# A first load cut in two, ten more filler matmuls behind the products of h, and new orders on four engines

## The chip, the cores and the metric

The kernel runs on all eight cores of one Trainium2 chip. Every core takes two of the sixteen sequences and the same weights, and no core speaks to another. The time is that of the slowest core, in microseconds (us) on the device; lower is better.

## What is computed

```
x = layernorm(x + attn(x)); x = layernorm(x + ffn(x))          # x: 16 x 256 x 256, float32
attn: t = depthwise 3-tap convolution of x over the tokens + conv_b
      u = x Wu' + bu;  v = x Wv' + bv;  h = relu(x Wg1' + bg1);  gates = sigmoid(h Wg2' + bg2)
      out = t + (cumsum(u*gates, tokens) * (v*gates)) Wu
ffn:  wq = ternary(w): groups of 64, scale = mean|w|, values -1, 0, 1 times scale
      hidden = silu(x gate') * (x up');  out = rms_norm(hidden) wq_proj'
```

## The kernel before

All engines run programs written out by hand, each in its own order, tied by semaphores. There are no loops over tiles: helpers with an index for the sequence (b, 0 or 1) and a token half (t) or a weight chunk (c or p) are called one after another, and the order of these calls is the schedule.

The SP queue issues two loads: `first` (x of sequence 0, Wg1, the small vectors, Wu and Wg2) and `later` (x of sequence 1 and Wv). The POOL queue issues six loads of ffn weights, which are cast to bfloat16 on the way. TensorE (PE) fills its time until `first` is there with 38 matmuls on constants (L680). Then it makes h (`h1_products`, L685), u (`u_products`, L698), the gates (`gate_products`, L692), the same for sequence 1, v, and with them the sums for the weight scales (L762) and the differences between scale and magnitude (L781, L784), which ScalarE (ACT) rounds into `w_rest` (`round_rest`, L281). VectorE (DVE) adds the taps of the convolution (`add_left_tap`, `add_right_tap`, L410 and L417), takes magnitudes of two weight chunks (`magnitudes`, L554), multiplies u with the gates (`gate_u`, L424, the tile `ugT`), sums along the tokens, multiplies with v, and turns each weight chunk into its ternary form by four operations: `mask` L386, `magnitude` L390, `keep` L395 and `give_sign` L400.

In the ffn, PE makes a pair of gate and up products (`gate_up`, L820, 16 matmuls), ACT the silu, DVE their product (`make_h`, L472) and a low part of it (`split_h`, L479). PE multiplies both parts with the projection (`down`, L836) and sums the squares (L849, L860, L868). What follows is a second norm with its root on POOL (L217), `normalize2` on DVE and four stores from the SP queue.

ACT's order at the start is `conv_middle(0)`, `relu_h1(0)`, `conv_middle(1)`, `tanh_gates(0)`, `bias_u(0)`. `conv_middle(1)` waits for `later`, and all behind it waits too. DVE's `gate_u(0)` stands behind `add_left_tap(1)`, `magnitudes(0)` and `add_right_tap(1)`, of which the first waits for `conv_middle(1)`.

Of the kernel before, what the change touches and what calls it, by code (L numbers as in the profile page):

```python
# [21 lines left out]
F32 = mybir.dt.float32  # L22
# [6 lines left out]
P = 128  # L29
NB = 2  # L30
L = 256
D = 256
R = 256
# [18 lines left out]
F_WU = F_SMALL + C_ALL  # L52
F_WG2 = F_WU + KD * R
FIRST = F_WG2 + P
STRIP = 32
# [6 lines left out]
STORE_ORDER = ((0, 0), (0, 1), (1, 0), (1, 1))  # L62
# [3 lines left out]
def build_program():  # L66
    nc = bass.Bass("TRN2", target_bir_lowering=False)  # L67
    d_first = nc.dram_tensor("first", [P, FIRST], F32, kind="ExternalInput").ap()
    d_later = nc.dram_tensor("later", [P, KD * L + KD * R], F32, kind="ExternalInput").ap()
# [3 lines left out]
    with ExitStack() as ctx:  # L73
# [16 lines left out]
        first, later = sb("first_sb", [P, FIRST]), sb("later_sb", [P, KD * L + KD * R])  # L90
        wg1T = first[:, F_WG1:F_SMALL].rearrange("p (k h) -> p k h", k=KD)
        small = first[:, F_SMALL:F_WU]
        wuT = first[:, F_WU:F_WG2].rearrange("p (k r) -> p k r", k=KD)
        wg2T = first[:, F_WG2:FIRST]
# [55 lines left out]
        x_in = [sem("first_in"), sem("later_in")]  # L150
        w_in = [sem(f"w_in{c}") for c in range(Q)]
# [33 lines left out]
        @block.sync  # L185
        def _(sp):
            sp.dma_start(first[:], d_first).then_inc(x_in[0], 16)
            sp.dma_start(later[:], d_later).then_inc(x_in[1], 16)
            for b, t in STORE_ORDER:
                sp.wait_ge(out_made[b][t], 1)  # L190
                sp.dma_start(d_out[:, b, t], out_tok[:, b, t]).then_inc(stored, 16)
            sp.wait_ge(stored, 16 * NB * TT)

        @block.gpsimd
        def _(pool):
            def load_weights(c):
# [41 lines left out]
            root_rms(0, 1)  # L238
            root_rms(1, 0)
            root_rms(1, 1)  # L240
            root2(0, 0)
            root2(0, 1)
            root2(1, 0)
            root2(1, 1)

        @block.scalar
        def _(act):
# [80 lines left out]
            magnitudes(4)  # L328
            round_rest(1)
            magnitudes(5)  # L330
# [4 lines left out]
            round_x1(0)  # L335
            round_rest(4)
            split_x1(0)
            round_rest(5)
            silu_gate(0, 0)
            normalize1(1, 0)  # L340
            normalize1(1, 1)
            silu_gate(0, 1)
            round_h(0, 0)
            square_h(0, 0)
            round_x1(1)
            square_h(0, 1)
            silu_gate(0, 2)
            round_h(0, 1)
            split_x1(1)
            silu_gate(0, 3)  # L350
            square_h(0, 2)
            square_h(0, 3)
            silu_gate(1, 0)
            round_h(0, 3)
            silu_gate(1, 1)
            square_h(1, 0)
            round_h(0, 2)
            round_h(1, 0)
            round_h(1, 1)
            silu_gate(1, 2)  # L360
            square_h(1, 1)
            round_h(1, 2)
            silu_gate(1, 3)
            square_h(1, 2)
# [4 lines left out]
        def _(dve):  # L369
# [198 lines left out]
            prepare_small()  # L568
            add_left_tap(0)
            negate_identity()  # L570
# [11 lines left out]
            running_sum(1)  # L582
            stats_y(0, 0)
            gate_sum(1)
            aggregate_y(0, 0)
            floor_rows(1)
            mask(0)
            magnitude(0)
# [3 lines left out]
            aggregate_y(0, 1)  # L592
            keep(0)
            add_eps1(0, 1)
            shift_y(0, 0)
            magnitude(1)
            times_v(1)
            shift_y(0, 1)
            floor_top()
            mask(2)  # L600
            floor_rows(2)
            stats_y(1, 0)
            magnitude(2)
            aggregate_y(1, 0)
            give_sign(0)
            add_eps1(1, 0)
            magnitude(3)
            mask(1)
            stats_y(1, 1)
            scale_eps()  # L610
            aggregate_y(1, 1)
            keep(1)
            keep(2)
            add_eps1(1, 1)
            give_sign(1)
            give_sign(2)
            shift_y(1, 0)
            make_h(0, 0)
            shift_y(1, 1)
            mask(3)  # L620
            mask(4)
            keep(3)
            make_h(0, 1)
            give_sign(3)
            magnitude(4)
            split_h(0, 0)
            make_h(0, 2)
            add_square(0, 1)
# [3 lines left out]
            split_h(0, 1)  # L632
            mask(5)
            make_h(1, 0)
            add_square(0, 2)
            make_h(1, 1)
            magnitude(5)
            add_square(0, 3)
            keep(5)
            split_h(0, 2)  # L640
            make_h(1, 2)
# [10 lines left out]
            split_h(1, 3)  # L652
            rms_under_root(1)
            stats_z(0, 0)
# [3 lines left out]
            add_eps2(0, 0)  # L658
            add_ffn(1, 0)
            aggregate_z(0, 1)  # L660
            stats_z(1, 0)
            add_eps2(0, 1)
            normalize2(0, 0)
            aggregate_z(1, 0)
            add_ffn(1, 1)
            add_eps2(1, 0)
            stats_z(1, 1)
            aggregate_z(1, 1)
            normalize2(0, 1)
            add_eps2(1, 1)  # L670
            normalize2(1, 0)
            normalize2(1, 1)

        @block.tensor
        def _(pe):
# [12 lines left out]
            def gate_products(b):  # L688
                pe.wait_ge(h1_relu, b + 1)
                for m in range(KR):  # L690
                    rows = slice(m * DH, (m + 1) * DH)
                    last = nc.tensor.matmul(ps_gate[b][m], wg2T[rows], h1[rows, b], start=True, stop=True)  # L692
                last.then_inc(gate_mm, 1)
# [8 lines left out]
            def u_products(b):  # L702
                pe.wait_ge(x_in[b], 16)
                products(ps_u[b], wuT, xT[b]).then_inc(u_mm, 1)
# [168 lines left out]
            warm_up(38)  # L873
            h1_products(0)
            u_products(0)
            gate_products(0)
            h1_products(1)
            u_products(1)
            conv_turned(0, 1)
            gate_products(1)  # L880
            scales_to_rows(0)
            conv_turned(0, 0)
            v_products(0)
            scale_less_abs(0)
            uv_products(0, 0)
            scales_to_rows(1)
            scale_less_abs(1)
            conv_turned(1, 0)
            uv_products(0, 1)
            turn_top()  # L890
            scale_less_abs(2)
            v_products(1)
            spread_top()
            scales_to_rows(2)
            scale_less_abs(3)
            uv_products(1, 0)
# [3 lines left out]
            conv_turned(1, 1)  # L900
            uv_products(1, 1)
# [3 lines left out]
            turn_x1(1)  # L905
            gate_up(0, 2)
            less_hi(1)
            gate_up(0, 3)
            gate_up(1, 0)
            gate_up(1, 1)  # L910
            down(0, 0, 1)
            down(0, 0, 0)
            down(0, 1, 1)
            gate_up(1, 2)
            gate_up(1, 3)
            down(0, 1, 0)
            square_sums(0)
            down(1, 0, 0)
            down(0, 2, 0)
            down(0, 2, 1)  # L920
            down(0, 3, 0)
            down(0, 3, 1)
            square_sums_but_last(1)
            square_sums_last(1)
            down(1, 1, 0)
            down(1, 2, 0)
            down(1, 3, 0)
            down(1, 0, 1)
            down(1, 1, 1)
            down(1, 2, 1)  # L930
            down(1, 3, 1)
# [38 lines left out]
```

## Time and profile before

| | |
|---|---|
| runs | 66.28, 70.6 and 71.0 us, median 70.6 |
| profiled execution | 66.44 us, span of its slowest core 64.6 us |
| spans of the eight cores | 59.9 to 64.6 us |
| busy on the slowest core | PE 55.3, DVE 50.3, ACT 34.9, POOL 14.5 us |

The span goes from the first to the last instruction of a core; 1.84 us of the profiled execution's time lie outside it. PE's busy time contains overlapping ends of matmuls, so that 85% there is not a limit. Four cores end at about 60 us and four at about 64.5 us though all run the same program, and so the cores have to be read one beside another.

### The profile page before, as it was taken

What the parts mean: (1) busy time and instruction counts of PE and PEld (TensorE: products, weight loads), DVE (VectorE), ACT (ScalarE), POOL (GpSimd) and SP (SyncE); (2) the same over time, 40 slices, a digit from 0 to 9 for tenths busy, and PEclk for the clock granted to TensorE, in tenths of its full rate; (3) what the DMA queues carried; (4) which work ended last, traced back from release to release, by engine and by line L of the source; (5) the groups of instructions that cost most, each with busy time, mean ns of one, the idle gap of its engine ahead of it and who ended that gap; (6) DMA issues with size and microseconds to landing.
All of it is one profiled execution on the core that took longest, in us unless ns stands there. A gap on an engine that the chain in (4) does not pass through costs nothing.

```text
span 64.6 us, 1337 instructions; the slowest of 8 cores (59.9 to 64.6 us)
## 1 busy us (share of the span) xinstructions
PE 55.3 (85%) x376; PEld 41.7 (65%) x376; DVE 50.3 (78%) x125; ACT 34.9 (54%) x58; POOL 14.5 (22%) x27
## 2 busy tenths in 40 slices
PE   3992599999989999999979899999999899997000
PEld 3991587684915657555658777888888698675000
DVE  1400158939988999999999999999999999955930
ACT  3500366476969588488276997697966324000000
POOL 4898000000000034414050000000000380633330
PEclk9999999999999999999999999999999999559955
DMA  0589999999800000000000000000000000001142
GB/s 0 134 235 257 166 164 142 158 166 174 148 5 15 0 0 0 0 0 0 0 5 10 0 0 0 0 0 0 0 0 5 10 0 0 0 0 38 43 160 84
DMA packets 1734, 3.42 MB, mean 53 GB/s; under 512 B 192, under 2 KB 704, under 8 KB 1728
## 3 DMA queue, kind: packets, MB, share of 16 engines
q0 software_dynamic: 864, 1.57, 16.5%
q1 hardware_dynamic: 864, 1.78, 9.9%
q8 instruction: 3, 0.05, 0.3%
q14 instruction: 3, 0.02, 0.1%
HBM read 4.40 MB, written 0.52 MB: 76 GB/s over the span
## 4 chain that ended last, share of the span: by engine, by line
PE 42%; DVE 26%; issue 16%; DMA 9%; POOLq 1%; DVEq 1%
PE bank L698 12%; DMA first_sb<-first 9%; PE bank L836 9%; PE bank L685 5%; PE bank L732 4%; DVE w_q L400 4%; DVE hT_lo L479 4%; DVE w_mag L390 3%; DVE sq_sum L488 3%; PE rest_banks L784 2%; DVE w_keep L395 2%; PE bank L692 2%; DVE w_keep L386 2%; DVE hT L472 2%; PE bank L868 2%
## 5 line engine op out<-in xcount | busy, mean ns | idle before, releaser
L836 PE MATMUL bank<-w_q,hT_hi 128*128 128x256 bf16 x32 | 8.9, 309 | 0.3 <-DVE hT_lo L479 0.3
L836 PE MATMUL bank<-w_q,hT_lo 128*128 128x256 bf16 x32 | 8.9, 310 | 0.0
L207 POOL TENSOR_TENSOR rstd<-veps,minus_half 128x1 f32<-128x1 f32 x4 | 3.2, 804 | 22.9 <-DVE veps L458 22.9
L281 ACT ACTIVATE w_rest<-rest_banks 128x1024 bf16<-128x1024 f32 x6 | 6.1, 1022 | 2.9 <-PE rest_banks L784 2.9
L212 POOL TENSOR_TENSOR rms_inv<-rms_base,minus_half 128x1 f32<-128x1 f32 x4 | 3.0, 775 | 19.3 <-DVE rms_base L510 19.3
L313 ACT ACTIVATE sq<-hT 128x512 f32<-128x512 f32 x8 | 5.0, 624 | 2.6 <-DVE hT L472 2.6
L479 DVE TENSOR_TENSOR hT_lo<-hT,hT_hi 128x512 f16<-128x512 f32 x8 | 5.3, 682 | 0.0
L308 ACT ACTIVATE hT_hi<-hT 128x512 f16<-128x512 f32 x8 | 4.8, 620 | 0.8 <-DVE hT L472 0.8
L680 PE MATMUL bank<-const-bfloat16-1.0 128*128 128x128 bf16 x38 | 4.2, 310 | 1.1 <-PEq L67 1.1
L820 PE MATMUL rest_banks<-x1T_hi,w_q 128*128 128x256 f16 x32 | 4.8, 272 | 0.3 <-DVE w_q L400 0.3
L820 PE MATMUL bank<-x1T_lo,w_q 128*128 128x256 f16 x32 | 4.8, 273 | 0.0
L820 PE MATMUL rest_banks<-x1T_lo,w_q 128*128 128x256 f16 x32 | 4.8, 273 | 0.0
L820 PE MATMUL bank<-x1T_hi,w_q 128*128 128x256 f16 x32 | 4.8, 272 | 0.0
L680 PEld LDWEIGHTS bank<-const-bfloat16-1.0 128*128 128x128 bf16 x38 | 4.0, 145 | 1.1 <-issue 1.1
L836 PEld LDWEIGHTS bank<-w_q,hT_hi 128*128 128x128 f16 x32 | 3.7, 116 | 1.3 <-issue 0.5
L732 PE MATMUL bank<-first_sb,goT 128*128 128x256 f32 x16 | 4.2, 384 | 0.3 <-DVE goT L445 0.3
L276 ACT ACTIVATE w_abs<-w_bf 128x1024 bf16<-128x1024 bf16 x4 | 4.1, 1051 | 0.0
L390 DVE TENSOR_TENSOR w_mag<-w_abs,w_rest 128x1024 bf16<-128x1024 bf16 x6 | 4.1, 679 | 0.0
L836 PEld LDWEIGHTS bank<-w_q,hT_lo 128*128 128x128 f16 x32 | 3.6, 111 | 0.7
L386 DVE TENSOR_TENSOR w_keep<-w_rest,w_abs 128x1024 bf16<-128x1024 bf16 x6 | 4.0, 684 | 0.0
L400 DVE SCALAR_TENSOR_TENSOR w_q<-w_bf,w_keep 128x512 uint32<-128x512 uint32 x6 | 4.0, 678 | 0.0
L395 DVE TENSOR_TENSOR w_keep<-w_mag,w_keep 128x1024 bf16<-128x1024 bf16 x6 | 4.0, 678 | 0.0
(107 smaller groups left out, 122.6 us busy)
## 6 DMA issues: line engine op xcount, KB each, us to landing
w_bf<-wffn POOLq DMA_DIRECT2D x6, 256.0 KB, 10.9
first_sb<-first SPq DMA_DIRECT2D x1, 711.5 KB, 5.9
later_sb<-later SPq DMA_DIRECT2D x1, 512.0 KB, 7.7
out<-out_tok SPq DMA_DIRECT2D x4, 128.0 KB, 1.8
```

The lines of the kernel that those rows point to most:

```text
L281: nc.scalar.activation(w_rest[:, c], rest_banks.rearrange("p s n -> p (s n)"), ACT.Copy).then_inc(w_rest_made, 1)
L313: nc.scalar.activation(sq[:, b, p], hT[:, b, p], ACT.Square).then_inc(sq_made[g], 1)
L386: nc.vector.tensor_tensor(w_keep[:, c], w_rest[:, c], w_abs[:, c], ALU.is_lt).then_inc(w_parts_made[c], 1)
L390: nc.vector.tensor_tensor(w_mag[:, c], w_abs[:, c], w_rest[:, c], ALU.add).then_inc(w_parts_made[c], 1)
L395: nc.vector.tensor_tensor(w_keep[:, c], w_mag[:, c], w_keep[:, c], ALU.mult).then_inc(w_kept_made[c], 1)
L400: nc.vector.scalar_tensor_tensor(w_q[:, c].bitcast(U32), w_bf[:, c].bitcast(U32), 0x80008000, w_keep[:, c].bitcast(U32), ALU.bitwise_and, ...
L479: nc.vector.tensor_tensor(hT_lo[:, b, p], halves(hT[:, b, p]), hT_hi[:, b, p], ALU.subtract).then_inc(h_lo[g], 1)
L680: nc.tensor.matmul(banks[5][:, 0:P], ones, ones, start=True, stop=True)
L698: last = nc.tensor.matmul(dst[:, m], w[:, k, m * P:(m + 1) * P], a[:, k], start=(k == 0), stop=(k == KD - 1))
L732: last = nc.tensor.matmul(ps_y[b][t], goT[:, b, k, t * P:(t + 1) * P], wuT[:, k], start=False, stop=(k == KR - 1), skip_group_check=True)
L820: last = nc.tensor.matmul(dst[:, kk], w[:, kd, s, kk * P:(kk + 1) * P], part[:, b, kd], start=(part is x1T_hi and kk == 0 and kd == 0), st ...
L836: last = nc.tensor.matmul(ps_down[b][t], part[:, b, p, kk, t * P:(t + 1) * P], w[:, (p % 2) * 2 + kk], start=(p == 0 and kk == 0 and part ...
```

## The change

The first load becomes two: `first` keeps x of sequence 0, Wg1 and the small vectors (783 columns of 128 partitions, float32), and a new load `second`, issued right behind it on the SP queue and ahead of `later`, brings Wu and Wg2 (640 columns). `gate_products` and `u_products` wait for `second`. The 38 filler matmuls become 34, and 10 more stand between `h1_products(0)` and `u_products(0)`. DVE, ACT, PE and POOL get new orders, and the last two stores change places. No computing instruction is removed or added beside the filler.

```diff
-F_WU = F_SMALL + C_ALL
-F_WG2 = F_WU + KD * R
-FIRST = F_WG2 + P
+FIRST = F_SMALL + C_ALL
+SECOND = KD * R + P
-STORE_ORDER = ((0, 0), (0, 1), (1, 0), (1, 1))
+STORE_ORDER = ((0, 0), (0, 1), (1, 1), (1, 0))
...
             sp.dma_start(first[:], d_first).then_inc(x_in[0], 16)
+            sp.dma_start(second[:], d_second).then_inc(second_in, 16)
             sp.dma_start(later[:], d_later).then_inc(x_in[1], 16)
...
             def gate_products(b):
+                pe.wait_ge(second_in, 16)
                 pe.wait_ge(h1_relu, b + 1)
...
             def u_products(b):
+                pe.wait_ge(second_in, 16)
                 pe.wait_ge(x_in[b], 16)
...
-            warm_up(38)
+            warm_up(34)
             h1_products(0)
+            warm_up(10)
             u_products(0)
             gate_products(0)
...
-            add_left_tap(0)
             negate_identity()
+            add_left_tap(0)
             add_right_tap(0)
...
             magnitudes(4)
+            magnitudes(5)
             round_rest(1)
-            magnitudes(5)
             round_rest(2)
```

TensorE at the start of the program, before (`const` is the filler, `first_sb` and `later_sb` the loaded tiles, h the output of relu):

```order
L680 MATMUL bank<-const-bfloat16-1.0 128x128 x38
L685 MATMUL bank<-first_sb 128x256 x2
L698 MATMUL bank<-first_sb 128x256 x4
L692 MATMUL bank<-h,first_sb 128x256
L692 MATMUL rest_banks<-h,first_sb 128x256
L685 MATMUL bank<-later_sb,first_sb 128x256 x2
```

and of the change:

```order
L683 MATMUL bank<-const-bfloat16-1.0 128x128 x34
L688 MATMUL bank<-first_sb 128x256 x2
L683 MATMUL bank<-const-bfloat16-1.0 128x128 x10
L702 MATMUL bank<-first_sb,second_sb 128x256 x4
L696 MATMUL bank<-h,second_sb 128x256
L696 MATMUL rest_banks<-h,second_sb 128x256
L688 MATMUL bank<-later_sb,first_sb 128x256 x2
```

The products of h now need only the short load, and those of u stand behind ten filler matmuls and the second load.

VectorE around the first product of the ffn (`hT`; `w_mag`, `w_keep` and `w_q` are steps of the ternary weights, `shift` of the first norm), before:

```order
L395 TENSOR_TENSOR w_keep<-w_mag,w_keep 128x1024 x2
L458 TENSOR_SCALAR veps<-mom 128x1
L400 SCALAR_TENSOR_TENSOR w_q<-w_bf,w_keep 128x512 x2
L463 SCALAR_TENSOR_TENSOR shift<-mom,rstd 128x1
L472 SCALAR_TENSOR_TENSOR hT<-bank,alpha,silu 128x512
L463 SCALAR_TENSOR_TENSOR shift<-mom,rstd 128x1
L386 TENSOR_TENSOR w_keep<-w_rest,w_abs 128x1024 x2
```

and of the change:

```order
L393 TENSOR_TENSOR w_mag<-w_abs,w_rest 128x1024 x2
L389 TENSOR_TENSOR w_keep<-w_rest,w_abs 128x1024
L403 SCALAR_TENSOR_TENSOR w_q<-w_bf,w_keep 128x512
L389 TENSOR_TENSOR w_keep<-w_rest,w_abs 128x1024
L403 SCALAR_TENSOR_TENSOR w_q<-w_bf,w_keep 128x512
L398 TENSOR_TENSOR w_keep<-w_mag,w_keep 128x1024 x2
L403 SCALAR_TENSOR_TENSOR w_q<-w_bf,w_keep 128x512
L475 SCALAR_TENSOR_TENSOR hT<-bank,alpha,silu 128x512
```

The first norm of sequence 1 now lies earlier, and the first ffn product later, behind more of the work on the weights.

## Rows read from the trace of the kernel before

**Rows 1.** The page: busy times on the slowest core, and GB/s in 40 slices.

```profile
PE 55.3 (85%) x376; PEld 41.7 (65%) x376; DVE 50.3 (78%) x125; ACT 34.9 (54%) x58; POOL 14.5 (22%) x27
...
GB/s 0 134 235 257 166 164 142 158 166 174 148 5 15 0 0 0 0 0 0 0 5 10 0 0 0 0 0 0 0 0 5 10 0 0 0 0 38 43 160 84
```

**Rows 2.** The cores: span of each and its mean granted TensorE clock.

```profile
core 1: 64.5 us, clock 0.999
core 2: 64.4 us, clock 0.951
...
core 4: 59.9 us, clock 0.975
...
core 7: 64.6 us, clock 0.949
```

**Rows 3.** Timeline (start, duration, idle before), first `ugT` on VectorE, cores 4, 2, 7, 1.

```profile
10.92 0.69 DVE L424 SCALAR_TENSOR_TENSOR ugT<-gateT,uT 128x512 f32<-128x512 f32 x1
...
13.78 0.69 DVE L424 SCALAR_TENSOR_TENSOR ugT<-gateT,uT 128x512 f32<-128x512 f32 x1 [0.95 <-ACT uT L264]
...
14.01 0.69 DVE L424 SCALAR_TENSOR_TENSOR ugT<-gateT,uT 128x512 f32<-128x512 f32 x1 [1.20 <-ACT uT L264]
...
15.52 0.69 DVE L424 SCALAR_TENSOR_TENSOR ugT<-gateT,uT 128x512 f32<-128x512 f32 x1 [2.40 <-ACT uT L264]
```

**Rows 4.** Timeline of core 4, TensorE's start.

```profile
1.09 4.21 PE L680 MATMUL bank<-const-bfloat16-1.0 128*128 128x128 bf16 x38 [1.09 <-PEq L67]
5.50 1.20 PE L685 MATMUL bank<-first_sb 128*128 128x256 f32 x4 [0.20 <-DMA first_sb<-first]
6.54 1.89 PE L698 MATMUL bank<-first_sb 128*128 128x256 f32 x8
```

**Rows 5.** Timelines of cores 1, 3 and 2, products of h and u on TensorE.

```profile
7.40 2.04 PE L685 MATMUL bank<-first_sb 128*128 128x256 f32 x4 [2.09 <-DMA first_sb<-first]
9.24 3.62 PE L698 MATMUL bank<-first_sb 128*128 128x256 f32 x8
...
6.13 1.10 PE L685 MATMUL bank<-first_sb 128*128 128x256 f32 x4 [1.47 <-DMA first_sb<-first]
...
6.67 2.05 PE L685 MATMUL bank<-first_sb 128*128 128x256 f32 x4 [1.36 <-DMA first_sb<-first]
```

**Rows 6.** Timeline of core 7, the SP queue's issues.

```profile
1.06 0.38 SPq L187 DMA_DIRECT2D first_sb<-first  x1
1.49 0.42 SPq L188 DMA_DIRECT2D later_sb<-later  x1
```

**Rows 7.** DMA issues (KB, us to landing): core 7's two, then core 2's `later`.

```profile
first_sb<-first SPq DMA_DIRECT2D x1, 711.5 KB, 5.9
later_sb<-later SPq DMA_DIRECT2D x1, 512.0 KB, 7.7
...
later_sb<-later SPq DMA_DIRECT2D x1, 512.0 KB, 8.1
```

**Rows 8.** Timeline of core 7, ScalarE and VectorE on `later_sb`.

```profile
9.63 1.08 ACT L271 ACTIVATE convT<-later_sb,conv_small,cw_mid 128x256 f32<-128x256 f32 x2
...
10.81 0.88 DVE L410 SCALAR_TENSOR_TENSOR convT<-later_sb,conv_small,convT 128x255 f32<-128x255 f32 x2 [0.20 <-ACT convT L271]
```

**Rows 9.** The tile `w_bf` on core 7: issues, and issue to landing of six loads.

```profile
L197 POOL DMA_DIRECT2D w_bf<-wffn x6: 553/570/726, 2.8 to 5.6; - x6
...
DMA to landing us min/median/max: 8.0/10.9/13.1
```

**Rows 10.** Windows (length, busy and count by engine, PEclk, DMA), core 4 from `ugT` on.

```profile
10.92:49.62 38.70, 37.17 (x271) 27.21 (x271) 37.68 (x79) 28.10 (x45) 5.70 (x7) 1.00 0.16 25
```

**Rows 11.** Windows, core 7, last `down` products.

```profile
54.00:58.00 4.00, 4.00 (x24) 3.03 (x24) 3.13 (x11) 0.04 (x1) 1.61 (x3) 0.59 0.00 0
```

**Rows 12.** Timeline of core 4, two parts of one `gate_up`.

```profile
30.75 0.60 PE L820 MATMUL rest_banks<-x1T_hi,w_q 128*128 128x256 f16 x4 [0.35 <-DVE w_q L400]
31.18 0.60 PE L820 MATMUL rest_banks<-x1T_lo,w_q 128*128 128x256 f16 x4
```

More of the change, by code:

```diff
@@ L68, in build_program @@
     d_first = nc.dram_tensor("first", [P, FIRST], F32, kind="ExternalInput").ap()
+    d_second = nc.dram_tensor("second", [P, SECOND], F32, kind="ExternalInput").ap()
     d_later = nc.dram_tensor("later", [P, KD * L + KD * R], F32, kind="ExternalInput").ap()
@@ L88, in build_program @@
         warm_out = sb("warm_out", [P, 1])
-        first, later = sb("first_sb", [P, FIRST]), sb("later_sb", [P, KD * L + KD * R])
+        first, second, later = (sb(n, [P, size]) for n, size in (
+            ("first_sb", FIRST), ("second_sb", SECOND), ("later_sb", KD * L + KD * R)))
         wg1T = first[:, F_WG1:F_SMALL].rearrange("p (k h) -> p k h", k=KD)
-        small = first[:, F_SMALL:F_WU]
-        wuT = first[:, F_WU:F_WG2].rearrange("p (k r) -> p k r", k=KD)
-        wg2T = first[:, F_WG2:FIRST]
+        small = first[:, F_SMALL:FIRST]
+        wuT = second[:, 0:KD * R].rearrange("p (k r) -> p k r", k=KD)
+        wg2T = second[:, KD * R:SECOND]
         wvT = later[:, KD * L:KD * L + KD * R].rearrange("p (k r) -> p k r", k=KD)
@@ L150, in build_program @@
         x_in = [sem("first_in"), sem("later_in")]
+        second_in = sem("second_in")
         w_in = [sem(f"w_in{c}") for c in range(Q)]
@@ L238, in _ @@
             root_rms(0, 1)
+            root_rms(1, 1)
             root_rms(1, 0)
-            root_rms(1, 1)
             root2(0, 0)
             root2(0, 1)
+            root2(1, 1)
             root2(1, 0)
-            root2(1, 1)
         @block.scalar
@@ L335, in _ @@
             round_x1(0)
+            normalize1(1, 0)
+            normalize1(1, 1)
             round_rest(4)
@@ L338, in _ @@
             round_rest(5)
+            round_x1(1)
             silu_gate(0, 0)
-            normalize1(1, 0)
-            normalize1(1, 1)
             silu_gate(0, 1)
+            square_h(0, 0)
             round_h(0, 0)
-            square_h(0, 0)
-            round_x1(1)
+            silu_gate(0, 2)
+            split_x1(1)
             square_h(0, 1)
-            silu_gate(0, 2)
+            silu_gate(0, 3)
             round_h(0, 1)
-            split_x1(1)
-            silu_gate(0, 3)
             square_h(0, 2)
+            silu_gate(1, 0)
             square_h(0, 3)
-            silu_gate(1, 0)
+            round_h(0, 2)
+            silu_gate(1, 1)
+            square_h(1, 1)
+            silu_gate(1, 2)
+            square_h(1, 0)
+            round_h(1, 0)
             round_h(0, 3)
[L355 to L358, printed above, removed]
+            square_h(1, 2)
             round_h(1, 1)
-            silu_gate(1, 2)
-            square_h(1, 1)
             round_h(1, 2)
             silu_gate(1, 3)
-            square_h(1, 2)
             square_h(1, 3)
@@ L568, in _ @@
             prepare_small()
+            negate_identity()
             add_left_tap(0)
-            negate_identity()
             add_right_tap(0)
@@ L582, in _ @@
             running_sum(1)
+            mask(0)
+            gate_sum(1)
             stats_y(0, 0)
-            gate_sum(1)
+            floor_rows(1)
             aggregate_y(0, 0)
-            floor_rows(1)
-            mask(0)
-            magnitude(0)
+            times_v(1)
             add_eps1(0, 0)
@@ L592, in _ @@
             aggregate_y(0, 1)
-            keep(0)
[L594 to L599, printed above, removed]
-            mask(2)
[L601 to L612, printed above, removed]
+            magnitude(1)
+            add_eps1(0, 1)
+            mask(1)
+            stats_y(1, 0)
+            shift_y(0, 0)
+            floor_top()
+            magnitude(0)
+            shift_y(0, 1)
+            aggregate_y(1, 0)
+            stats_y(1, 1)
+            add_eps1(1, 0)
+            keep(1)
+            aggregate_y(1, 1)
+            scale_eps()
+            add_eps1(1, 1)
+            floor_rows(2)
+            shift_y(1, 0)
+            keep(0)
+            shift_y(1, 1)
+            magnitude(2)
+            magnitude(3)
+            mask(3)
+            give_sign(0)
+            mask(2)
+            give_sign(1)
             keep(2)
-            add_eps1(1, 1)
-            give_sign(1)
+            keep(3)
             give_sign(2)
-            shift_y(1, 0)
             make_h(0, 0)
[L619 to L623, printed above, removed]
             give_sign(3)
             magnitude(4)
-            split_h(0, 0)
+            make_h(0, 1)
+            mask(4)
+            mask(5)
             make_h(0, 2)
-            add_square(0, 1)
+            magnitude(5)
             keep(4)
@@ L631, in _ @@
             give_sign(4)
-            split_h(0, 1)
-            mask(5)
+            split_h(0, 0)
             make_h(1, 0)
+            add_square(0, 1)
+            keep(5)
             add_square(0, 2)
             make_h(1, 1)
-            magnitude(5)
             add_square(0, 3)
-            keep(5)
             split_h(0, 2)
+            split_h(0, 1)
             make_h(1, 2)
@@ L652, in _ @@
             split_h(1, 3)
+            stats_z(0, 0)
             rms_under_root(1)
-            stats_z(0, 0)
             add_ffn(0, 1)
@@ L658, in _ @@
             add_eps2(0, 0)
+            add_ffn(1, 1)
+            aggregate_z(0, 1)
+            stats_z(1, 1)
+            normalize2(0, 0)
+            add_eps2(0, 1)
+            aggregate_z(1, 1)
             add_ffn(1, 0)
-            aggregate_z(0, 1)
+            add_eps2(1, 1)
             stats_z(1, 0)
-            add_eps2(0, 1)
-            normalize2(0, 0)
             aggregate_z(1, 0)
-            add_ffn(1, 1)
+            normalize2(0, 1)
             add_eps2(1, 0)
[L667 to L670, printed above, removed]
+            normalize2(1, 1)
             normalize2(1, 0)
-            normalize2(1, 1)
         @block.tensor
@@ L878, in _ @@
             u_products(1)
+            conv_turned(0, 0)
+            gate_products(1)
             conv_turned(0, 1)
-            gate_products(1)
             scales_to_rows(0)
-            conv_turned(0, 0)
             v_products(0)
             scale_less_abs(0)
+            v_products(1)
             uv_products(0, 0)
@@ L887, in _ @@
             scale_less_abs(1)
-            conv_turned(1, 0)
             uv_products(0, 1)
             turn_top()
+            conv_turned(1, 0)
+            uv_products(1, 0)
             scale_less_abs(2)
-            v_products(1)
             spread_top()
+            conv_turned(1, 1)
+            uv_products(1, 1)
+            scale_less_abs(3)
             scales_to_rows(2)
-            scale_less_abs(3)
-            uv_products(1, 0)
             turn_x1(0)
@@ L899, in _ @@
             less_hi(0)
-            conv_turned(1, 1)
-            uv_products(1, 1)
+            turn_x1(1)
             scale_less_abs(5)
@@ L904, in _ @@
             gate_up(0, 1)
-            turn_x1(1)
+            less_hi(1)
             gate_up(0, 2)
-            less_hi(1)
             gate_up(0, 3)
@@ L910, in _ @@
             gate_up(1, 1)
+            down(0, 0, 0)
+            gate_up(1, 2)
             down(0, 0, 1)
-            down(0, 0, 0)
+            gate_up(1, 3)
             down(0, 1, 1)
-            gate_up(1, 2)
-            gate_up(1, 3)
             down(0, 1, 0)
             square_sums(0)
-            down(1, 0, 0)
             down(0, 2, 0)
             down(0, 2, 1)
+            down(1, 0, 0)
             down(0, 3, 0)
+            down(1, 0, 1)
             down(0, 3, 1)
@@ L924, in _ @@
             square_sums_last(1)
+            down(1, 1, 1)
+            down(1, 2, 1)
+            down(1, 3, 1)
             down(1, 1, 0)
@@ L927, in _ @@
             down(1, 3, 0)
[L928 to L931, printed above, removed]
     return nc
@@ L958 @@
     wg2 = np.asarray(L0_attn_Wg2).T.reshape(DH, KR, P).transpose(1, 0, 2).reshape(P, P)
-    weights = [wg1, small, _features_first(np.asarray(L0_attn_Wu)).reshape(P, KD * R), wg2]
+    second = np.ascontiguousarray(np.concatenate([_features_first(np.asarray(L0_attn_Wu)).reshape(P, KD * R), wg2], axis=1))
     wv = _features_first(np.asarray(L0_attn_Wv)).reshape(P, KD * R)
@@ L964 @@
         xT = [_features_first(x[c * NB + b]).reshape(P, KD * L) for b in range(NB)]
-        ins.append({"first": np.ascontiguousarray(np.concatenate([xT[0]] + weights, axis=1)),
-                    "later": np.ascontiguousarray(np.concatenate([xT[1], wv], axis=1)), "wffn": wffn})
+        ins.append({"first": np.ascontiguousarray(np.concatenate([xT[0], wg1, small], axis=1)),
+                    "second": second, "later": np.ascontiguousarray(np.concatenate([xT[1], wv], axis=1)), "wffn": wffn})
     res = run_bass_kernel_spmd(build_program(), ins, core_ids=list(range(CORES)))
```

## The prediction

> **What bounds the kernel now.** I read the page, then the cores, then timelines of a quick and of the late cores side by side. The page names PE as busiest [rows 1], but its ends overlap, so that alone bounds nothing. The cores tell more: 59.9 us on core 4, 64.4 to 64.6 us on cores 1, 2 and 7 [rows 2]. One instruction sorts them: the first `ugT` on VectorE starts at 10.92, 13.78, 14.01 and 15.52 us on cores 4, 2, 7 and 1 [rows 3]. Span less that start is 48.98 (core 4), 48.98 (core 1), 50.62 (core 2) and 50.59 (core 7). So behind `ugT` all cores take 49.0 us, and two take 1.6 us more. The 49.0 is a chain through VectorE: from `ugT` to the end of the last ffn product on core 4 it is busy 37.68 of 38.70 us [rows 10]; 1.02 us of idle is all that an order could win there.
>
> The 1.6 us is the clock at the end: on core 7 the granted clock is 0.59 from 54 to 58 us, at the lower of its two levels (1.2 GHz) for most of it, while PE is busy for all 4.00 us [rows 11].
>
> What is lost before `ugT`: the filler ends at 1.09 + 4.21 = 5.30 us [rows 4]. Core 4 starts h at 5.50 and u 1.04 us later. Core 1 starts h at 7.40, u 1.84 us later, and its eight u records take 3.62 instead of 1.89 us [rows 4, 5]. That is the 1.2 GHz level, seen in the rows' lengths. Core 3 waited until 6.13 us (the 1.47 in its row counts filler records that are missing) and had the full level (1.10 us), core 2 until 6.67 us and had not (2.05 us) [rows 5]. So a pause of 0.8 us behind the filler cost nothing, and one of 1.4 us did. Core 1 loses 1.9 us by the late load and 0.8 + 1.7 = 2.5 us by the clock, 4.4 of the 4.6 us between it and core 4.
>
> **The load, cut.** `first` shrinks from 711.5 KB [rows 7] to 783 x 4 x 128 bytes = 391.5 KB. On core 7 the old one lands at 1.06 + 5.9 = 7.0 us [rows 6, 7]. Early bound of the new landing: all bytes moved on the core are its own. Slices are 1.615 us, so 134 and 235 GB/s [rows 1] move 216 KB by 3.2 us and 596 KB (of 1,000 bytes) by 4.8; 401 are reached at 4.0. Late bound: the last 320 KB at the pace of `later`, 512 KB between 7.0 and 1.49 + 7.7 = 9.2 us, cost 1.4 us, so 5.6 us. I take 5.0, nearer the late end since weights share the engines from 2.8 us on [rows 9]. The filler of 34 ends at 1.09 + 34/38 x 4.21 = 4.9 us, so the pause is 0.1 us, at most 0.7: under core 3's 0.8, which was harmless.
>
> **h, ten filler matmuls, u.** h starts at 5.0 and may begin at the lower level: between 1.04 and 1.84 us long. The filler is at least half the old 0.111 us each, so 0.55 to 1.1 us. PE is free for u at 6.6 to 7.9 us. `second` has the same bytes ahead of its end as the old load had, so it lands at 7.0 to 7.3 us on late cores. On quick cores the filler takes 0.6 us off PE where it ran straight on; I cost that at nothing, since they have 4 us to spare. From u's start to `ugT` core 4 needed 10.92 - 6.54 = 4.4 us, so u allows `ugT` at 11.7 us, and 12.3 in the worst case of the filler.
>
> **What is late next.** `later` carries x of sequence 1, and `ugT` stands behind its taps. On core 7 it lands at 9.2; ScalarE took it at 9.63 [rows 8], held 0.4 us by `relu_h1(0)`, which h's earlier end takes away. VectorE was free for `ugT` at 14.01 - 1.20 = 12.8 [rows 3]; less 0.4 is 12.4, that is landing + 3.2. On core 2 `later` landed at 1.49 + 8.1 = 9.6 us, so `ugT` goes to 12.8 us: there VectorE was free at 13.78 - 0.95 = 12.8 already. Moving `negate_identity` and the taps of sequence 0 forward gives nothing where the wait for `later` comes behind them. The weights of chunk 0 land at 2.8 + 8.0 = 10.8 us [rows 9], ahead of their use at about 11.2: cover of 0.4 us. SP's extra issue delays that of `later` by 0.43 us [rows 6]; I cost it at nothing, as the queue is then still moving the bytes ahead of it. Uncovered it would be 0.4 us.
>
> The transfer that split loads add is weighed against a rule. In the rows `later`, issued 0.43 us behind `first`, lands 2.2 us after it with 512 KB, a pace of 233 KB per us, which leaves no room for a separate fixed part. The Trainium skill (DMA: Bandwidth & Descriptors, Anatomy of one DMA) gives each transfer a fixed cost of about 2.0 us beside its bytes. Were that paid one after another, all behind `second` would come 2 us later and the sum would be the 65.6 us of rival 2; the trace so far speaks against it.
>
> **The new orders.** The sets of instructions on each engine are as before. From `ugT` to the last `make_h` the bounds are a gain of 1.0 us (the idle of rows 10) and, for a loss, one wait of the largest kind among these rows, 1.2 us. Following both orders by these durations, the first norm of sequence 1 comes earlier and the first `make_h` about 1.5 us later, with the ternary work ahead of it already done; the last `make_h` moves by 0.3 us or less. ScalarE's `magnitudes(5)` now stands ahead of `round_rest(1)` and waits for the last weights, 5.6 + 13.1 = 18.7 us [rows 9], ahead of where `round_rest(1)` is due on a late core (about 20 us). I take 0. Four of 28 last `down` matmuls move ahead of the sums of squares: 0 to 0.4 us; they take the place of work, not of idle time, so 0. POOL's roots and the stores change places only as VectorE's work does: 0.
>
> **Sum.** `ugT` at 12.8 + 49.0 = 61.8 us on the latest core, against 64.6. The profiled execution has 66.44 - 64.6 = 1.84 us outside its span: **63.6 us**, 4.2% under 66.44. The three runs shown have a median of 70.6 and a lowest of 66.28; the profiled one is at their low end, 4.2 us under the median.
>
> **Rivals.**
> 1. The clock falls at the end of the latest core again, as on 2 of 8 cores. Nothing in the change takes the sparse sums of squares away. 61.8 + 1.6 + 1.84 = 65.2 us. Against it: six cores have none. Chance 0.2.
> 2. `second` and `later` land 2 us late. `ugT` at 14.8, 65.6 us. Chance 0.08.
> 3. **Slower.** VectorE reaches the first `make_h` later, and PE, with three `gate_up` ahead and each waiting in turn, has pauses between 26 and 36 us; the clock falls there. A `gate_up` is four parts of 0.44 us [rows 12], so 1.75 us, and costs as much again at the lower level. Three of them: 61.8 + 5.2 + 1.84 = 68.9 us. It decides for slower from 4.1 us, so from the third on. For it: a pause of 0.35 stands there now. Against: VectorE has work throughout, and no core shows a fall there. Chance 0.08.
> 4. The change doesn't do what it says: the short load lands hardly earlier since the late cores are starved of bandwidth, the clock stays low through u, or the filler is in the way. `ugT` at 14 to 15.5 on one core, about 65.5 to 66.5 us. Chance 0.12.
>
> **Numbers.** My forecast, 63.6 us, keeps 0.52, its own range being 62.6 to 64.8. The whole range is 62.4 to 68.0: below, most of the order's gain; above, the rivals but the third, and the same 4.2 us above the forecast at which the median of the runs shown stands. A comparison of this kernel tells 2% from no change, here 1.3 us. Faster by over 2%: the forecast and some of rivals 1 and 2, 0.6. Within 2%: the rest of 1, 2 and 4, 0.29. Slower: rival 3 and a loss in the orders on top of 4, 0.11.
>
> **What would show it.** h at about 5 us on every core, u by 7.5 with eight records in about 1.9 us, no core with `ugT` after 13 us, and spans of 60 to 62 us, less scattered than 59.9 to 64.6. Span less the start of `ugT` near 49.0 says that the orders are neutral. I am wrong if that difference is over 50, if u's records still take over 3 us, or if `later` lands past 10 us.

## The result and the profile after

The changed kernel takes 63.92 us in the median of four runs (63.66 to 64.25). Against the kernel before the ratio is 0.959, with a 95% interval of 0.954 to 0.964: 4.1% faster. Every ratio here leaves out the runs in a slower state that these kernels sometimes fall into, such as the 70.6 and 71.0 us of the kernel before; by its runs of 66.28 and 66.36 us alone the gain would be 3.6%. The forecast was 63.6 us. The profiled execution took 63.81 us, of which 62.0 are the slowest core's span.

The page of the kernel after, its span, busy times, GB/s in 40 slices and DMA issues (KB, us to landing):

```profile
span 62.0 us, 1354 instructions; the slowest of 8 cores (60.7 to 62.0 us)
...
PE 52.7 (85%) x382; PEld 40.0 (64%) x382; DVE 50.0 (81%) x125; ACT 34.5 (56%) x58; POOL 14.1 (23%) x27
...
GB/s 0 87 320 166 230 161 147 176 156 159 165 73 0 0 0 0 0 0 0 5 0 0 11 0 0 0 0 0 0 0 5 11 0 0 0 0 0 85 169 85
...
later_sb<-later SPq DMA_DIRECT2D x1, 512.0 KB, 8.4
...
first_sb<-first SPq DMA_DIRECT2D x1, 391.5 KB, 3.6
second_sb<-second SPq DMA_DIRECT2D x1, 320.0 KB, 5.1
```

VectorE has as much work as before (50.0 against 50.3 us), so the gain is not work saved [rows 1]. The spread of the cores is gone: 60.7 to 62.0 us, where it was 59.9 to 64.6 [rows 2]. Three of the four quick cores became slower by 0.9 to 1.3 us and the four late ones faster by 2.5 to 3.5, and only the latest counts.

TensorE's start on core 1 after, the answer to the first two rows of [rows 5]:

```profile
4.78 1.10 PE L688 MATMUL bank<-first_sb 128*128 128x256 f32 x4
5.72 0.75 PE L683 MATMUL bank<-const-bfloat16-1.0 128*128 128x128 bf16 x10
6.82 1.96 PE L702 MATMUL bank<-first_sb,second_sb 128*128 128x256 f32 x8 [0.36 <-DMA second_sb<-second]
...
10.47 1.10 PE L688 MATMUL bank<-later_sb,first_sb 128*128 128x256 f32 x4 [1.05 <-DMA later_sb<-later]
```

The products of h start 2.6 us earlier and those of u 2.4 us earlier, and u's eight records take 1.96 us instead of 3.62: the 2.4 GHz level. The level is read here from the lengths of the records, as in the prediction: the profile's granted clock does not show the low one there, since it gives 0.999 for core 1 before [rows 2], the core with the 3.62. Then TensorE waits 1.05 us for `later`.

The products of h are not at the full level on every core: their four records take 1.10 us on cores 1 and 5, 1.33 to 1.39 on cores 0, 3 and 7, and 1.82 to 2.02 on cores 2, 4 and 6.

The issue of `later`, ScalarE and VectorE on the same core, to be read beside [rows 3, 6, 8]:

```profile
1.96 0.42 SPq L191 DMA_DIRECT2D later_sb<-later  x1
...
10.42 1.09 ACT L274 ACTIVATE convT<-later_sb,conv_small,cw_mid 128x256 f32<-128x256 f32 x2 [3.65 <-DMA later_sb<-later]
...
11.61 0.88 DVE L413 SCALAR_TENSOR_TENSOR convT<-later_sb,conv_small,convT 128x255 f32<-128x255 f32 x2 [3.24 <-ACT convT L274]
...
13.53 0.69 DVE L427 SCALAR_TENSOR_TENSOR ugT<-gateT,uT 128x512 f32<-128x512 f32 x1
```

`later` is issued at 1.96 us and lands 8.4 us after it, at 10.4; `ugT` follows at landing + 3.2. On the eight cores `ugT` starts at 11.99 to 13.53 us (10.92 to 15.52 before), and the rest of the span behind it is 48.5 to 49.1 us, without the two cores at 50.6.

### The profile page after: what moved, and what is told of

It reads as the page before. It is cut to its first block, busy times and chain, and to the rows that moved or that the text cites. A ratio compares the mean times of both kernels' runs of the same rounds, so it can differ in the third digit from the quotient of the medians.

```text
span 62.0 us, 1354 instructions; the slowest of 8 cores (60.7 to 62.0 us)
## 1 busy us (share of the span) xinstructions
PE 52.7 (85%) x382; PEld 40.0 (64%) x382; DVE 50.0 (81%) x125; ACT 34.5 (56%) x58; POOL 14.1 (23%) x27
## 4 chain that ended last, share of the span: by engine, by line
PE 66%; DMA 14%; issue 6%; DVE 4%; ACT 2%; SPq 1%; POOLq 1%; DVEq 0%; ACTq 0%
DMA later_sb<-later 14%; PE bank L841 12%; PE bank L825 12%; PE rest_banks L825 11%; PE bank L702 9%; PE bank L737 6%; PE rest_banks L789 3%; PE rest_banks L786 2%; PE bank L730 2%; PE bank L688 2%; ACT w_rest L284 2%; PE bank L767 2%; PE bank L873 1%; PE bank L865 1%; PE bank L854 1%
## 5 line engine op out<-in xcount | busy, mean ns | idle before, releaser
L841 PE MATMUL bank<-w_q,hT_hi 128*128 128x256 bf16 x32 | 7.3, 272 | 0.0
L841 PE MATMUL bank<-w_q,hT_lo 128*128 128x256 bf16 x32 | 7.3, 272 | 0.0
L737 PE MATMUL bank<-second_sb,goT 128*128 128x256 f32 x16 | 4.1, 379 | 0.0
L841 PEld LDWEIGHTS bank<-w_q,hT_hi 128*128 128x128 f16 x32 | 3.2, 100 | 0.8 <-issue 0.5
L825 PEld LDWEIGHTS bank<-x1T_hi,w_q 128*128 128x128 bf16 x32 | 3.0, 97 | 1.2 <-issue 0.9
```

The costliest lines, as they stand in the source:

```text
L737: last = nc.tensor.matmul(ps_y[b][t], goT[:, b, k, t * P:(t + 1) * P], wuT[:, k], start=False, stop=(k == KR - 1), skip_group_check=True)
L825: last = nc.tensor.matmul(dst[:, kk], w[:, kd, s, kk * P:(kk + 1) * P], part[:, b, kd], start=(part is x1T_hi and kk == 0 and kd == 0), st ...
L841: last = nc.tensor.matmul(ps_down[b][t], part[:, b, p, kk, t * P:(t + 1) * P], w[:, (p % 2) * 2 + kk], start=(p == 0 and kk == 0 and part ...
```

## The experiments

Twelve kernels, three timed rounds each. Ratios are to the kernel before, run beside them. The first four ran on one chip, the next four (more filler, `later` cut, the gates first, both edits) on a second and the last four on a third.

**The loads alone.** Three loads and the filler 34 + 10, with every engine order of the kernel before:

```diff
+            sp.dma_start(second[:], d_second).then_inc(second_in, 16)
             sp.dma_start(later[:], d_later).then_inc(x_in[1], 16)
...
-            warm_up(38)
+            warm_up(34)
             h1_products(0)
+            warm_up(10)
```

> The kernel before with the two loads and the filler 34 + 10, all engine orders as before. Theory A (the gain is the head of the late cores: u's products off the low clock level): spans of 60.5 to 62.3 us and 63.7 to 64.3 us in all, the first ugT at 12 to 13.5 us on every core, span less ugT near 49.0. Theory B (the new orders give the gain): about 66.4 us, or at least over 65.4.

64.8 us in the median (63.7 to 65.12), ratio 0.960 (0.941 to 0.980). `ugT` started at 12.29 to 13.43 us on the eight cores. The interval is wide, but all four runs lie below all ten of the next kernel, which has the orders without the loads (65.88 to 67.33). So the loads and the filler bring the gain without any new order. Core 6 had 50.15 us behind `ugT` for a low clock at its end.

**The orders alone.** The changed kernel with one load of 711.5 KB and 38 filler matmuls ahead of h (the diff above the other way round).

> The changed kernel's orders with one first load of 711.5 KB and 38 filler matmuls ahead of h. Theory A: 66.0 to 66.6 us, the late cores again with h or u at the low level and ugT at 13.8 to 15.5 us, and 48.6 to 49.0 us behind it. Theory B: 64.0 us, with ugT as late as before but under 47 us behind it.

67.04 us (65.88 to 67.33), ratio 0.991 (0.983 to 0.999): less than 2% off the kernel before. On its core 3 the head is the old one:

```profile
8.24 2.04 PE L685 MATMUL bank<-first_sb 128*128 128x256 f32 x4 [2.93 <-DMA first_sb<-first]
10.08 3.62 PE L698 MATMUL bank<-first_sb 128*128 128x256 f32 x8
```

The load landed late, h and u ran at the low level, `ugT` came at 16.32 us and the rest took 49.2. The theory that the orders make the gain falls.

Two other cores of these two kernels bear on the pause behind the filler. The first line is core 6 here, the second core 7 of the loads alone:

```profile
7.03 1.10 PE L685 MATMUL bank<-first_sb 128*128 128x256 f32 x4 [1.72 <-DMA first_sb<-first]
...
5.77 2.05 PE L688 MATMUL bank<-first_sb 128*128 128x256 f32 x4 [0.88 <-DMA first_sb<-first]
```

A pause of 1.72 us left h at the full level (and u, 1.89 us), and one of 0.88 us did not. So the length of the pause alone does not decide.

**The ten filler matmuls.** The changed kernel without them:

```diff
             h1_products(0)
-            warm_up(10)
             u_products(0)
```

> The changed kernel without the ten filler matmuls between h and u. On its cores second lands 1.3 to 1.6 us behind the end of h where it is latest. Theory A as I hold it (a pause of 1.4 us cost the clock, one of 0.8 did not): one or two cores show u at the low level, 64.0 to 65.5 us. Theory C (the ten do nothing, since the earlier bytes alone matter): 63.9 us and u's eight records in 1.9 us on all cores.

64.28 us (63.78 to 64.8), ratio 0.960 (0.949 to 0.972), not to be told from the changed kernel. TensorE on its core 0:

```profile
4.68 1.09 PE L688 MATMUL bank<-first_sb 128*128 128x256 f32 x4
7.15 1.97 PE L702 MATMUL bank<-first_sb,second_sb 128*128 128x256 f32 x8 [1.38 <-DMA second_sb<-second]
```

A pause of 1.38 us, and u at the full level behind it; so on all eight cores (1.96 or 1.97 us). The ten are not needed for the clock. My expectation that one or two cores would lose it was wrong: 1.36 us of pause behind filler alone ended in the low level on core 2 [rows 5], 1.38 us behind filler and h did not. That the products of h in between make the difference is not shown, as the 1.72 us behind filler alone above did no harm either.

**One load, bridged by filler.** The kernel before with a longer filler:

```diff
-            warm_up(38)
+            warm_up(62)
```

> The kernel before with 62 filler matmuls in place of 38, one first load, old orders: the filler ends at about 6.6 us (38 at 0.111 us, the rest at about 0.056). Theory A: the clock is all of it; h starts at 6.7 to 7.4 at the full level, ugT at or under 12.8 us, 63.6 to 64.2 us, as good as the cut load. Theory C (x and Wg1 must be there earlier): over 65 us, since the load still lands at 7.0 to 7.3 us on the late cores.

71.14 us (70.03 to 71.52), worse than the kernel before, whose 13 runs beside it have a median of 66.91. But not by its head: h took 1.08 or 1.10 us and u 1.89 us on all eight cores, and `ugT` started at 11.49 to 13.56 us, as with the cut load. That half of theory A held and theory C fell. The loss is elsewhere. The cores of this kernel, and windows of core 4 (length, busy time and count of PE, PEld, DVE, ACT, POOL, then granted clock, DMA share, GB/s):

```profile
core 3: 61.8 us, clock 0.975
core 4: 69.2 us, clock 0.812
core 5: 67.7 us, clock 0.840
core 6: 61.4 us, clock 0.997
```

```profile
9.00:10.00 1.00, 1.00 (x8) 0.56 (x6) 1.00 (x4) 0.27 (x1) 0.00 (x0) 1.00 0.96 152
10.00:11.00 1.00, 1.00 (x7) 0.69 (x4) 0.42 (x2) 1.00 (x3) 0.00 (x0) 0.95 1.04 176
12.00:60.00 48.00, 47.03 (x294) 34.11 (x295) 42.23 (x89) 29.46 (x48) 6.03 (x8) 0.81 0.14 22
```

The granted clock of cores 4 and 5 goes to 0.81, neither of the two levels, at about 11 us and stays there to the end of the products. In each of the six runs both cores of at least one neighbouring pair had it, and such cores ended at 67.4 to 69.7 us. The cores outside such pairs ended at 60.6 to 64.2 us. Some runs of the kernel before have such a pair too: one of 13 on this chip (71.17 us, cores 0 and 1 at 0.815 and 0.829), five of seven on the second and three of seven on the third. None of the changed kernel's eight runs has one.

The Trainium skill (TensorE: Matmul & The Clock Gate, Part 1: The HAM clock gate) describes such a third state, 13/16 of the clock once three cores of a die run dense matmuls. The 0.81 agrees with the 13/16. By the Trainium skill it takes the whole die; the trace does not agree, as cores 4 and 5 had it while 6 and 7 of the same die show 0.997 and 0.995.

**More filler behind h.** To see whether filler at the full level brings the 0.81:

```diff
             h1_products(0)
-            warm_up(10)
+            warm_up(34)
```

> The changed kernel with 34 instead of 10 filler matmuls between h and u (1.9 us at the full level). Theory D (it is filler at the full level on both cores of a pair that brings the granted clock of 0.81 which the long filler showed): at least one pair at 0.81 to 0.84, 69 to 71.5 us. Theory E (it comes from one long load and h late on all cores, not from the filler): no clock under 0.9; u at 7.0 to 8.2 us, later still sets ugT, 63.8 to 64.5 us.

64.38 us (63.78 to 64.44), ratio 0.964 (0.952 to 0.976), no core under 0.97, though the kernel before had a pair at 0.81 in five of its seven runs beside it. Theory D falls. The place costs little because `later` comes after it anyway. What sends a pair to 0.81 stays open.

**`later` cut too.** x of sequence 1 and Wv as two loads:

```diff
             sp.dma_start(later[:], d_later).then_inc(x_in[1], 16)
+            sp.dma_start(wv_sb[:], d_wv).then_inc(wv_in, 16)
```

> The changed kernel with its third load cut too: x of sequence 1 (256 KB) first, Wv (256 KB) as a fourth load that v_products waits for. Theory A (the landing of later now sets the start of ugT, landing + 3.1): x of sequence 1 lands about 1.1 us earlier (256 KB at 233 KB per us), ugT 0.7 to 1.1 us earlier on the late cores, 63.0 to 63.4 us. Rival: each further load costs what it brings (later lands 0.5 us later in the changed kernel than before), or the weights that follow become the bound: 63.9 us or more.

64.94 us in the median of six runs, from 63.08 to 70.83; two of them had a pair at 0.81. There is no ratio for it. In the profiled execution cores 0, 1 and 2 had `ugT` at 11.81 to 12.47 us, but then 50.0 to 50.5 us instead of 48.7. Windows of its core 0:

```profile
26.00:28.00 2.00, 1.29 (x10) 0.64 (x11) 1.94 (x10) 1.92 (x3) 1.26 (x2) 1.00 0.00 0
28.00:30.00 2.00, 1.22 (x6) 0.54 (x7) 2.00 (x6) 1.70 (x4) 0.00 (x0) 1.00 0.02 4
30.00:32.00 2.00, 1.91 (x8) 0.89 (x9) 2.00 (x4) 0.86 (x2) 0.00 (x0) 0.58 0.00 0
32.00:34.00 2.00, 2.00 (x12) 1.47 (x11) 1.50 (x3) 1.09 (x2) 0.00 (x0) 0.56 0.03 8
```

TensorE is busy for 2.5 of 4 us from 26 to 30, and then its clock falls to the lower level until about 34. This is the place of rival 3, and it led to the last four kernels. The thin stretch does not bring the fall by itself: core 6 of the same execution was busy for 2.47 of these 4 us and kept 1.00.

**The gates first.** `gate_u(0)` and `running_sum(0)` ahead of the taps of sequence 1, ScalarE alike:

```diff
             relu_h1(0)
-            conv_middle(1)
             tanh_gates(0)
             bias_u(0)
+            conv_middle(1)
...
             add_right_tap(0)
-            add_left_tap(1)
-            magnitudes(0)
-            add_right_tap(1)
             gate_u(0)
-            magnitudes(1)
             running_sum(0)
+            add_left_tap(1)
+            magnitudes(0)
+            add_right_tap(1)
+            magnitudes(1)
```

> The changed kernel with gate_u(0) and running_sum(0) ahead of the taps of sequence 1 on VectorE, and tanh_gates(0) and bias_u(0) ahead of conv_middle(1) on ScalarE, so that the first ugT waits for u alone. Theory A in its strong form (all behind ugT takes 49 us whatever comes first): ugT at 11.0 to 11.9 us and 62 to 63 us in all. Rival F (the taps of sequence 1 only move behind, and VectorE's work, not ugT, is what the 49 us count): ugT earlier by 1 to 2 us, the rest longer by 1.0 to 2.2 us, 63.4 to 64.3 us; VectorE's wait for later is filled with 1.8 us of work at best.

67.01 us (66.26 to 72.23). `ugT` came at 10.86 to 11.90 us, as expected, and the rest took 51.6 to 53.5. The strong form of theory A is refuted, and the loss is larger than rival F had it. VectorE and TensorE on core 0:

```profile
10.86 0.69 DVE L427 SCALAR_TENSOR_TENSOR ugT<-gateT,uT 128x512 f32<-128x512 f32 x1 [3.03 <-ACT uT L267]
...
15.90 0.69 DVE L384 TENSOR_SCALAR_CACHE_REDUCE scale_rows<-bank 128x512 bf16<-128x512 f32 x1 [0.79 <-PE bank L767]
```

```profile
14.13 0.50 PE L767 MATMUL bank<-w_abs,to_rows 128*32 128x512 bf16 x2 [0.90 <-DVE w_abs L557]
15.26 0.50 PE L767 MATMUL bank<-w_abs,to_rows 128*32 128x512 bf16 x2 [0.62 <-DVE w_abs L557]
```

VectorE waited 3.03 us for u with the taps behind it, and the magnitudes, now later, held TensorE 0.90 and 0.62 us and in turn VectorE. So on the cores at 51.6 to 52.0 us the part behind `ugT` is about 3 us longer than in the changed kernel: the work moved into it takes 1.9 us on core 0 (12.80 to 14.69 us) and VectorE's wait for TensorE 0.79. On the three at 53.2 to 53.5 us the clock fell as well, on cores 2 and 4 right behind these waits, on core 5 at 32 us. Windows of core 4, one of the slowest:

```profile
12.00:16.00 4.00, 2.33 (x12) 0.90 (x10) 3.29 (x7) 2.19 (x6) 0.00 (x0) 0.95 1.11 165
16.00:20.00 4.00, 4.00 (x13) 2.72 (x13) 2.29 (x5) 1.69 (x2) 0.00 (x0) 0.62 0.39 69
```

So the slowest cores pay 1.6 us for the clock on top. The start of `ugT` marks the time only while the same work stands ahead of it.

**Both edits together.**

> Both edits of the two kernels above. Theory A: under 62.8 us. Rival F: as the better of the two, 63.0 to 63.4 us, since VectorE waits for later no more and the start is then set by u's own chain.

66.78 us (66.47 to 66.96), `ugT` at 11.04 to 11.80 us, the rest 51.7 to 53.5. The cut of `later` does not heal the order: in the profiled execution six of the eight cores had such a fall, five of them at 15 to 20 us.

**The thin stretch filled.** The changed kernel with filler in TensorE's two pauses:

```diff
             turn_x1(0)
+            pe.wait_ge(top_floored, 1)
+            warm_up(10, 1)
             scale_less_abs(4)
             less_hi(0)
             turn_x1(1)
+            warm_up(10)
```

> The changed kernel with ten filler matmuls behind turn_x1(0) (into bank 1) and ten behind turn_x1(1) (into bank 5), in TensorE's pauses of 0.69 and 0.57 us at 27 to 31 us. Theory G (the new orders thin TensorE out there, and on some cores the clock then falls from about 30 to 34 us and costs 1.7 us, as rival 3 had it): no core over 61.9 us by that fall, its clock 1.00 from 28 to 36 us on all cores, 63.2 to 63.8 us. Rival H (the pauses are not what it falls by, or the filler pushes work back): as the changed kernel, 63.7 to 64.3 us, with a fall left on some core.

**With `later` cut and the filler:**

> The kernel with later cut in two loads, and the twenty filler matmuls in the pauses. Theory A with G: x of sequence 1 lands about 1 us earlier than later did, and without the fall at 30 us that is kept: 62.8 to 63.3 us. Rival H: 64.3 to 65 us again, with 0.79 of clock from 28 to 36 us on some cores.

**With `later` cut in two, and the old orders:**

> The kernel before's orders with four loads (first, second, x of sequence 1, Wv) and the filler 34 + 10. Theory G (the fall at 30 us belongs to the new orders): clock 1.00 from 28 to 36 us on all cores, 63.0 to 63.6 us, save where the clock falls at the last products (1.6 us on that core, then 64.5). Rival: it falls there too, so that it does not hang on the orders.

**The changed kernel again,** beside these three:

> The changed kernel itself once more, beside the three above on the same chip. All theories: 63.7 to 64.3 us. Theory G: where a core is over 62 us, its clock is under 1.00 at 28 to 36 us or its later lands past 10 us.

| | median (range), us | ratio (95%) |
|---|---|---|
| changed kernel again | 64.29 (64.09 to 65.55) | 0.960 (0.956 to 0.965) |
| thin stretch filled | 63.25 (63.09 to 72.83) | 0.945 (0.941 to 0.949) |
| later cut, filled | 63.70 (63.19 to 65.55) | 0.950 (0.938 to 0.962) |
| later cut, old orders | 64.37 (64.21 to 64.39) | 0.963 (0.959 to 0.966) |

One of the filled kernel's four runs, at 72.83 us, is of the 0.81 kind. In the other three (63.09 to 63.33 us) the twenty filler matmuls beat both kernels, by 1.6% against the changed one beside it; that is less than 2%, but the two intervals do not touch. On the changed kernel's slowest core, 7, the part behind `ugT` takes 50.19 us, on the other seven 48.4 to 48.9. TensorE and windows of core 7:

```profile
29.12 0.63 PE L746 MATMUL bank<-ident,x_tok 128*128 128x128 f32 x4 [0.15 <-ACT x_tok L290]
30.34 0.47 PE L786 MATMUL rest_banks<-scale_rows,from_rows 32*128 32x512 bf16 x2 [0.60 <-ACT w_rest L284]
30.75 1.04 PE L789 MATMUL rest_banks<-w_abs,neg_ident 128*128 128x512 bf16 x2
31.58 1.06 PE L825 MATMUL bank<-x1T_hi,w_q 128*128 128x256 f16 x4
32.43 1.06 PE L825 MATMUL bank<-x1T_lo,w_q 128*128 128x256 f16 x4
```

```profile
30.00:32.00 2.00, 1.66 (x6) 0.71 (x7) 2.00 (x5) 0.80 (x3) 0.00 (x0) 0.63 0.00 0
32.00:34.00 2.00, 2.00 (x11) 1.44 (x10) 1.73 (x3) 1.39 (x2) 0.00 (x0) 0.52 0.00 0
```

The second pause stands on its core 0 too, whose clock did not fall:

```profile
30.10 0.39 PE L786 MATMUL rest_banks<-scale_rows,from_rows 32*128 32x512 bf16 x2 [0.60 <-ACT w_rest L284]
```

The same place in the filled kernel, TensorE on core 0 and a window of the slowest core, 6:

```profile
29.51 0.74 PE L683 MATMUL bank<-const-bfloat16-1.0 128*128 128x128 bf16 x10
30.28 0.39 PE L786 MATMUL rest_banks<-scale_rows,from_rows 32*128 32x512 bf16 x2
30.60 0.60 PE L789 MATMUL rest_banks<-w_abs,neg_ident 128*128 128x512 bf16 x2
31.11 0.60 PE L825 MATMUL bank<-x1T_hi,w_q 128*128 128x256 f16 x4
```

```profile
30.00:32.00 2.00, 1.99 (x21) 1.18 (x18) 2.00 (x4) 1.32 (x3) 0.00 (x0) 1.00 0.02 4
```

The pause is taken by the filler, nothing behind it is pushed back, and 28 to 36 us are at 1.00 on all eight cores. In the three runs without a pair at 0.81 no core has the mean clock of 0.961 to 0.963 that goes with the fall, while each of the changed kernel's four beside it has one or two. So theory G holds, as far as three runs can say. With `later` cut as well, one unprofiled run (65.55 us) has a core of 63.8 us at 0.966; where its clock fell is not known. The old orders have no fall there, but core 6 of theirs fell at its last products (50.27 us behind `ugT`, clock 0.50 from 53 to 56 us) and the cut of `later` brought them nothing.

Nor did it bring anything to the filled kernel. VectorE on the cut one's core 0:

```profile
9.23 0.88 DVE L415 SCALAR_TENSOR_TENSOR convT<-later_sb,conv_small,convT 128x255 f32<-128x255 f32 x2 [0.85 <-ACT convT L276]
11.83 0.43 DVE L559 TENSOR_SCALAR w_abs<-w_bf 128x1024 uint16<-128x1024 uint16 x1 [1.72 <-DMA w_bf<-wffn]
...
12.96 0.69 DVE L429 SCALAR_TENSOR_TENSOR ugT<-gateT,uT 128x512 f32<-128x512 f32 x1
```

The taps start early, and then VectorE waits 1.72 us for the first weights, which landed 8.9 us after their issue at 2.8. Behind `later` stands the next load, and `ugT` is where it was.

## Why the prediction was right, and where it was not

- **Head of the late cores.** As forecast: h at 4.68 to 4.88 us (about 5; 1.10 to 2.02 us long, where I had at most 1.84), u from 6.49 to 7.51 in 1.94 to 1.97 us, no low level in u. The loads-alone and orders-alone kernels show that this is the gain, and the long filler shows that the low level can be kept away without a cut too, with `ugT` as early.
- **The ten filler matmuls.** Costed at nothing, and no cost can be told from the noise, but they bring nothing either. The pause limit that I read from the rows (0.8 harmless, 1.4 not) does not hold: 1.38 us was harmless behind h, 1.72 us behind filler alone, and 0.88 us was not. Its use for the new pause (at most 0.7, so harmless) came out well for another reason than the one given: u was quick on every core, whatever level h had.
- **`later` and SP's extra issue: a step that failed in size.** I took the issue 0.43 us later at nothing. On core 1 `later` landed at 10.4 us where I had 9.6 as the latest, and on quick core 4 at 1.96 + 6.8 = 8.8 where it had been 7.4. Over the eight cores it takes 7.0 us from issue to landing in the mean, before as after, and lands at 9.0 us in the mean instead of 8.5. Those are one execution each, with cores up to 1.4 us off the mean. The other profiled executions make the shift less sure: `later` lands at 8.5, 8.8 and 9.0 us in the three kernels with one first load, and at 8.8 to 9.7 us, 9.1 in the mean, in the seven with `second` ahead of an uncut `later`. So between a third and a half of a microsecond goes through; on core 1 a transfer 0.3 us longer than the longest before came on top. So `ugT` was at 13.53 us on the latest core, not 12.8. Both that and the landing are past the limits of 13 and 10 us that I had set for being right.
- **What follows `ugT`.** 49.0 us taken, 48.5 measured on that core. It is not the new orders that save this half microsecond: the loads alone have 48.5 to 49.0 us on seven cores, the orders alone 49.0 to 49.6 on seven. What does was not followed. The two errors, +0.7 and -0.5, cancel to 0.2 us: 62.0 for 61.8, with 1.81 us outside the span for 1.84. Part of the right total is this luck.
- **Rival 1** (fall at the end): I wrote that nothing in the change takes it away. In the ten executions profiled with the new orders no core had it; in the four with the old ones it was on 2 cores before, 1 in the loads-alone kernel, 2 with the long filler and 1 with `later` cut. That the orders remove it is likely from these counts, not shown by an edit.
- **Rival 3** (fall at 30 us): the place and the mechanism are real, its price was mis-sized, and I had held against it that VectorE has work throughout, which did not prevent it. The clock falls once, from about 30 to 34 us, and that costs about 1.6 us, not 5.2, so the changed kernel stays faster than before with it. And it is common: a core of mean clock 0.961 to 0.963 and 62.2 to 63.8 us is in all four runs of the changed kernel beside the filled one and, at 62.1 to 62.5 us, in two of its first four. It cost the runs that had it little (64.03 and 64.25 us against 63.66 and 63.81), since it came on cores that had time to spare. That the new orders are neutral in sum because they trade one fall for the other is my reading of these counts, not shown by an edit.
- **Rival 2** (loads 2 us late): not seen. `second`, issued 0.43 us after `first`, landed 1.9 us behind it on core 1 with 320 KB, and on core 3 at 1.49 + 4.1 = 5.6, 1.2 us behind; `later` lands 0.3 to 0.5 us later in the mean. The Trainium skill (DMA: Bandwidth & Descriptors, Anatomy of one DMA) puts a fixed cost of about 2.0 us on a DMA of the GpSimd path. These loads go over the SP queue, and by the landings above no such cost is paid once per load in a row.

## What to carry to other kernels

When cores that run one program end apart, sort them by the first instruction whose start differs as their ends do; a late load may be charged twice, by its wait and by a low TensorE clock behind it. Cutting a load so that the first work needs less of it mends both, but each cut exposes the next load in line, here `later` and then the weights, so stop when the next one stands close. After a change of order look at TensorE's thin stretches and at its clock a few us behind them: twenty filler matmuls in its pauses were worth 1.6% here, and filler in a place without need was worth nothing.

## What the runs showed of the hardware that I had not expected

- The granted clock of 0.81 comes to both cores of a neighbouring pair, not to a die, about 11 us into the kernel, and lasts to the end of its products; such cores took 67.4 to 69.7 us instead of 61 to 64. Six of six runs with 62 filler matmuls ahead of one load had it, where the kernel before had it in one of 13 beside them, and none of four with 34 + 34 around h, where the kernel before had it in five of seven. The cause is open.
- TensorE's clock falls in the middle of the kernel on cores where it never stands still for 1 us there, behind two pauses of 0.7 and 0.6 us among light work. Not on every core with these pauses: on one of eight in one execution and three of eight in another. Filling the two kept it away in the three runs of that kernel without a pair at 0.81.
- A load on the SP queue that was issued 0.47 us later, with the queue still busy with earlier bytes, landed later by 0.3 to 0.5 us in the mean. The same load lands up to 2.2 us apart on the cores of one execution (5.9 to 8.1 us from issue before), so one core alone cannot show the shift.
